# Relation attention over 16 graphs: where the mask left of the diagonal is added, and how many score banks there are

### What does this kernel compute?

```python
e_struct = einsum('bid,bjd,rd->bijr', x, x, a_rel)
tenc = cos(adj[..., None] * time_w)
e_time = einsum('bijt,rt->bijr', tenc, t_rel)
e = leaky_relu(e_struct + e_time, 0.2)
sel = take_along_axis(e, clip(adj - 1, 0, 4)[..., None], -1)[..., 0]
alpha = softmax(where((adj >= 1) & (adj <= 5), sel, -9e15), -1)
out = layernorm(x + einsum('bij,bjd->bid', alpha, x))
```

### What does the change do?

In odd batches the mask of the blocks left of the diagonal is no longer a product: once all columns before it have been read, GpSimd starts a DMA that adds `bits` (bf16) onto the stored fp32 scores, and TensorE transposes the masked block once. Even batches keep the bf16 product. The scores go through three banks in turn instead of two; the third takes the PSUM space of `ps_small`, whose small results move to `ps_o` and `ps_x`, with two new waits for that, and `batch_maximum` moves on VectorE from step 6 to the end of step 5.

```diff
+SCORE_BANKS = 3
+def score_bank(n):
+    return n % (2 * GROUPS) % SCORE_BANKS
+def bank_user(n):
+    return max(m for m in range(n - 2 * SCORE_BANKS, n) if score_bank(m) == score_bank(n))
...
-        ps_scores = psum("ps_scores", [P, 2, BANK])
+        ps_scores = psum("ps_scores", [P, SCORE_BANKS, BANK])
...
-        ps_small = psum("ps_small", [P, BANK])
...
+        def row_masked(q):
+            c, pair = q % TILES, q // PAIR
+            per_pair = HALF_TILES - 1 + c % 2
+            return (row_mask_added[c % 2], 16 * (per_pair * pair + (c + 1) // 2), 16 * per_pair)
+        def bits_used(q):
+            c = q % TILES
+            if c == 0:
+                return []
+            return [row_masked(q)] if q // TILES % 2 == 1 else [(sT_ready, q // TILES * (TILES - 1) + c, 2 * (TILES - 1))]
...
-                          (sT_ready, (j - BITS_SLOTS) // TILES * (TILES - 1) + (j - BITS_SLOTS) % TILES, 2 * (TILES - 1)))
+                          *bits_used(j - BITS_SLOTS))
...
+            def mask_row(q, loop):
+                c, half = q % TILES, q // TILES % 2
+                if c == 0 or half == 0:
+                    return
+                until_all(pool, loop, (bits_ready, q + 1, PAIR), (masked_ready, q, PAIR),
+                          (sT_ready, (q - 2) // TILES * (TILES - 1) + (q - 2) % TILES, 2 * (TILES - 1)))
+                pool.dma_start(blocks_of_row(half, c, 0, c), bits[:, q % BITS_SLOTS, 0:c * P].rearrange("p (a j) -> p a j", j=P),
+                               accum_op=ALU.add).then_inc(row_mask_added[q % 2], 16)
...
             def step(q, loop):
+                if present(q + 2, loop):
+                    mask_row(q + 2, loop)
                 if present(q + CONVERTED, loop):
                     convert(q + CONVERTED, loop)
...
-                if q % TILES == 6 and present(q + 2, loop):
-                    batch_maximum(q // TILES + 1, loop)
...
                 normaliser(q, 6, loop)
+                if q % TILES == 5 and present(q + 3, loop):
+                    batch_maximum(q // TILES + 1, loop)
...
+                if half == 1:
+                    semaphore, count, per_pair = row_masked(q)
+                    until(pe, semaphore, count, loop, per_pair)
+                    for a in range(c):
+                        last = pe.transpose(ps_sT[:, a, :], block_at(half, c, a), ident[:])
+                    last.then_inc(sT_ready, 1)
+                    return
                 until(pe, bits_ready, q + 1, loop, PAIR)
...
-                    until(pe, group_stored, n - 1, loop, 2 * GROUPS)
+                    until(pe, group_stored, bank_user(n) + 1, loop, 2 * GROUPS)
...
+                if g % TILES == (PREP + 6) % TILES:
+                    until(pe, neg_max_ready, (g - PREP) // TILES + 2, loop, 2)
...
-                until(pe, neg_max_ready, n, loop, 2)
-                pe.transpose(ps_small[:, 0:P], spread_max[:], ident[:]).then_inc(max_turned, 1)
+                until(pe, ax_lo_ready, (min(n * TILES - 4 + PREP, ALL - 2) if loop is None else n * TILES - 4 + PREP) // 2 + 1, loop, PAIR // 2)
+                pe.transpose(ps_x[:, 0, 0, :], spread_max[:], ident[:]).then_inc(max_turned, 1)
```

More of the change, by code:

```diff
@@ L187, in relation_attention @@
         g_ps_scores = ps_sT[:].rearrange("p c i -> p (c i)")
-        g_ps_pT = ps_scores[:].rearrange("p h (c i) -> p (h c) i", i=P)
+        g_ps_pT = ps_scores[:, 0:2, :].rearrange("p h (c i) -> p (h c) i", i=P)
         g_ps_o = ps_o[:, 0, 0:D]
@@ L205, in relation_attention @@
         adj_loaded = [sem(f"adj_loaded_{k}") for k in range(ADJ_SLOTS)]
+        row_mask_added = [sem(f"row_mask_added_{k}") for k in range(2)]
         mask_turned = [sem(f"mask_turned_{k}") for k in range(MASK_SLOTS)]
@@ L479, in steep_scores @@
                     act.activation(blocks_of_row(half, row, column, count),
-                                   ps_scores[:, n % 2, 0:count * P].rearrange("p (c i) -> p c i", i=P), ACT.Relu,
+                                   ps_scores[:, score_bank(n), 0:count * P].rearrange("p (c i) -> p c i", i=P), ACT.Relu,
                                    bias=steep_c[:, 0:1], scale=STEEP).then_inc(steep_ready, 1)
@@ L587, in time_terms @@
                 dve.wait_ge(c_summed, 1)
-                dve.tensor_copy(c_all[:], ps_small[:, 0:R])
-                dve.tensor_scalar(steep_c[:], ps_small[:, 0:1], STEEP, None, ALU.mult).then_inc(c_ready, 1)
+                dve.tensor_copy(c_all[:], ps_o[:, 0, 0:R])
+                dve.tensor_scalar(steep_c[:], ps_o[:, 0, 0:1], STEEP, None, ALU.mult).then_inc(c_ready, 1)
             def mask_scores(q, loop):
@@ L621, in leaky_scores @@
                     blocks = blocks_of_row(half, row, column, count)
-                    dve.tensor_tensor_reduce(out=blocks, in0=ps_scores[:, n % 2, 0:count * P].rearrange("p (c i) -> p c i", i=P),
+                    dve.tensor_tensor_reduce(out=blocks, in0=ps_scores[:, score_bank(n), 0:count * P].rearrange("p (c i) -> p c i", i=P),
                                              in1=blocks, scale=SLOPE, scalar=-3.0e38, op0=ALU.add, op1=ALU.max,
@@ L633, in batch_maximum @@
                 until(dve, max_turned, n + 1, loop, 2)
-                dve.tensor_reduce(neg_max[:, n % 2:n % 2 + 1], ps_small[:, 0:P], AX_X, ALU.max, negate=True).then_inc(neg_max_ready, 1)
+                dve.tensor_reduce(neg_max[:, n % 2:n % 2 + 1], ps_x[:, 0, 0, :], AX_X, ALU.max, negate=True).then_inc(neg_max_ready, 1)
             def invert(q, loop):
@@ L791, in _ @@
             dve.wait_ge(suspects_summed, 1)
-            dve.tensor_copy(flag[:], ps_small[0:1, 0:1]).then_inc(flag_ready, 1)
+            dve.tensor_copy(flag[:], ps_x[0:1, 0, 0, 0:1]).then_inc(flag_ready, 1)
             dve.wait_ge(flag_ready, 1)
@@ L807, in warm_up @@
                 for _ in range(count):
-                    pe.transpose(ps_small[:, 0:P], ident[:], ident[:])
+                    pe.transpose(ps_o[:, 0, 0:P], ident[:], ident[:])
             def transpose_scores(q, loop):
@@ L826, in multiply_scores @@
                     until(pe, ax_lo_ready, batch * (TILES // 2) + row // 2 + 1, loop, PAIR // 2)
-                    until(pe, group_stored, n - 1, loop, 2 * GROUPS)
+                    until(pe, group_stored, bank_user(n) + 1, loop, 2 * GROUPS)
                     width = max(count, 2) * P
-                    target = ps_scores[:, n % 2, 0:width]
+                    target = ps_scores[:, score_bank(n), 0:width]
                     columns = slice(column * P, column * P + width)
@@ L876, in step @@
                     pe.wait_ge(time_terms_ready, 1)
-                    pe.matmul(ps_small[:, 0:R], ones[0:T, :], phase[:, 3, :], start=True, stop=True).then_inc(c_summed, 1)
+                    pe.matmul(ps_o[:, 0, 0:R], ones[0:T, :], phase[:, 3, :], start=True, stop=True).then_inc(c_summed, 1)
             def general():
@@ L911, in _ @@
             pe.wait_ge(suspect_ready, 1)
-            pe.matmul(ps_small[0:1, 0:1], suspect[:, 1:2], ones[:, 0:1], start=True, stop=True).then_inc(suspects_summed, 1)
+            pe.matmul(ps_x[0:1, 0, 0, 0:1], suspect[:, 1:2], ones[:, 0:1], start=True, stop=True).then_inc(suspects_summed, 1)
             pe.wait_ge(flag_ready, 1)
```

### What does the profiler show before the change?

One profiled execution on the slowest core, in us unless ns is written; L12 is line 12 of the kernel. 1 busy time (PEld: TensorE's weight loads), 2 busy tenths in 40 slices (PEclk: granted clock), 3 DMA queues, 4 the chain that ended last, 5 costly groups with the idle time before them and its releaser, 6 DMA issues.

```text
span 733.1 us, 18746 instructions
## 1 busy us (share of the span) xinstructions
PE 699.3 (95%) x5416; PEld 667.9 (91%) x5416; DVE 623.5 (85%) x1717; ACT 528.6 (72%) x1018; POOL 449.6 (61%) x514
## 2 busy tenths in 40 slices
PE   6789999999999999999999999999999999999794
PEld 5689999999989999899998999989998999999794
DVE  4687988999979899798987999799997999998675
ACT  5577777778777787687777687777776777777563
POOL 2545667585664847467594675747666484766940
PEclk9999999999999999999999999999999999999997
DMA  4875748678585855649476594856758476575612
GB/s 129 260 230 165 198 151 225 188 193 229 156 219 168 231 193 175 209 153 257 153 219 195 156 262 144 233 175 179 225 160 237 147 211 210 159 228 152 172 41 88
DMA packets 149757, 137.00 MB, mean 187 GB/s; under 512 B 84160, under 2 KB 133312, under 8 KB 149696
## 3 DMA queue, kind: packets, MB, share of 16 engines
q1 hardware_dynamic: 148384, 136.35, 63.7%
q10 hardware_dynamic: 1312, 0.01, 0.1%
HBM read 100.67 MB, written 16.78 MB: 160 GB/s over the span
## 4 chain that ended last, share of the span: by engine, by line
PE 73%; DVE 12%; issue 8%; POOL 2%; ACT 2%; DVEq 1%; DMA 0%; SPq 0%; POOLq 0%; ACTq 0%
PE ps_o L853 38%; PE ps_scores L833 24%; PE ps_sT L818 5%; DVE pT_lo L600 4%; PE ps_x L843 3%; PE ps_sT L819 3%; DVE probs L595 2%; DVE ax_lo L609 2%; DVE leaky L622 1%; DVE y L642 1%; POOL y L411 1%; ACT leaky L479 1%; POOL bits L397 1%; POOL x_hi L403 1%; DVE xT_lo L606 1%
## 5 line engine op out<-in xcount | busy, mean ns | idle before, releaser
L853 PE MATMUL ps_o<-x_hi,pT_hi 128*128 128x258 f32 x1024 | 299.3, 292 | 4.1 <-POOL x_lo L405 4.1
L853 PE MATMUL ps_o<-x_hi,pT_lo 128*128 128x258 f32 x1024 | 290.7, 284 | 0.0
L853 PE MATMUL ps_o<-x_lo,pT_hi 128*128 128x258 f32 x1024 | 289.7, 283 | 0.0
L397 POOL TENSOR_SCALAR bits<-adj_rows 128x1024 bf16<-128x1024 int32 x128 | 137.1, 1071 | 201.3 <-PE ps_sT L819 177.2
L479 ACT ACTIVATE leaky<-ps_scores,steep_c 128x256 f32<-128x256 f32 (+2 forms) x192 | 111.8, 583 | 175.3 <-PE ps_scores L833 172.8
L853 PEld LDWEIGHTS ps_o<-x_hi,pT_hi 128*128 128x128 f32 x1024 | 194.5, 190 | 5.7 <-POOL x_lo L405 4.3
L853 PEld LDWEIGHTS ps_o<-x_lo,pT_hi 128*128 128x128 f32 x1024 | 195.0, 190 | 0.6
L853 PEld LDWEIGHTS ps_o<-x_hi,pT_lo 128*128 128x128 f32 x1024 | 194.2, 190 | 0.0
L600 DVE TENSOR_TENSOR pT_lo<-probs,pT_hi 128x1024 fp32r<-128x1024 f32 x128 | 178.9, 1397 | 7.7 <-ACT pT_hi L445 6.1
L405 POOL TENSOR_TENSOR x_lo<-x_rows,x_hi 128x256 fp32r<-128x256 f32 x128 | 147.4, 1152 | 10.7
L833 PE MATMUL ps_scores<-xT_hi,ax_hi 128*128 128x384 f32 (+2 forms) x384 | 135.0, 351 | 17.1 <-DVE maxes L622 12.1
(11 more groups left out here) (80 smaller groups left out, 944.8 us busy)
## 6 DMA issues: line engine op xcount, KB each, us to landing
adj_rows<-in_adj_dram SPq DMA_DIRECT2D x128, 512.0 KB, 3.9
x_prep<-in_x_dram SPq DMA_DIRECT2D x64, 256.0 KB, 2.9
x_rows<-in_x_dram SPq DMA_DIRECT2D x64, 256.0 KB, 2.9
out_dram<-y SPq DMA_DIRECT2D x30, 512.0 KB, 3.6
maskT<-bits SPq DMA_TRANSPOSE x128, 2.8
out_dram<-y SPq DMA_DIRECT2D x1, 768.0 KB, 3.7
out_dram<-y SPq DMA_DIRECT2D x1, 256.0 KB, 3.1
a_cols<-in_L_gnn_a_rel_dram ACTq DMA_DIRECT2D x2, 2.5 KB, 3.2
```

Source lines behind the costliest of these rows:

```text
L397: pool.tensor_scalar(bits[:, j % BITS_SLOTS, :], adj_rows[:, j % ADJ_SLOTS, :], -1.0, MASKED, ALU.add, ALU.mult).then_inc(bits_ready, 1)
L853: last = pe.matmul(ps_o[:, q % 2, 0:DS], left[:, q % 2, a, :], right[:, half, a, :], start=(a == 0 and m == 0), stop=(a == TILES - 1 and m ...
```

### How long did it take before?

| | |
|---|---|
| time, median of 3 runs | 735.64 us (734.56 to 736.34) |
| the profiled execution's own time, and its span | 734.9 us, 733.1 us |
| TensorE busy | 699.3 us, 95% |
| VectorE busy | 623.5 us, 85% |
| ScalarE busy | 528.6 us, 72% |
| GpSimd busy | 449.6 us, 61% |
| granted TensorE clock, mean | 0.99 |
| DMA: moved, largest queue's share of 16 engines | 137.00 MB, 63.7% |

### What was predicted before the run?

TensorE, busy 95% of the span, was taken to set the pace: 735.6 - 13.6 (products) - 10 (third bank) = 712 us, plus 8 us for late transfers gave 720 us, range 704 to 748 at 8 in 10.

### What happened to the run time?

The kernel now needs 3.3% more time.

The kernel after the change takes 759.53 us in the median of 4 runs (758.07 to 760.38), against 735.63 us before: 1.0329 times the time, 95% interval 1.0312 to 1.0346. It is 24 us slower, where 16 us faster was forecast.

A forecast was written before the change was run, and what follows sets the result against it.

The forecast's parts named there:

- products that are dropped: TensorE, odd batches, blocks left of the diagonal: 224 blocks lose their bf16 product, 0.06 us each, gaining 13.6 us.
- a third score bank: TensorE's score product waits 12.1 us for VectorE to release one of two banks; another bank saves some 10 us.
- late transfers: Accumulating mask transfers in odd batches may just fit about 6.5 us; some long rows arrive late, 8 us in all.
- VectorE, 85% busy, has room: VectorE, across the kernel: taken to have slack after the change, so no loss was counted for it.
- rows 4 to 7: Long rows of odd batches: in the slower case their masks each arrive some 1.5 us late, TensorE waiting 6 us a batch.
- The way to the other side: Odd batches: accumulation at half rate or worse costs 48 us against 24 gained, about 760 us; chance of slower 0.27.

### Why was the prediction wrong?

The forecast was 720 us, in a range of 704 to 748. It held a gain of 13.6 us for products that are dropped (224 of 0.06 us each, which is rather 13.4), 10 us for a third score bank, and a loss of 8 us for late transfers. The measured time was 759.5 us, against 735.6 us before.

**The main cause, and the step that failed.** The forecast counted one cost of an accumulating transfer, that it may land late, and gave the issue on GpSimd no price beyond the delay before it; "VectorE, 85% busy, has room" closed the matter. The runs put 32.4 us on starting the transfers, where nobody waits for them. With GpSimd in the order of the change but starting no transfer the kernel took 709.95 us; with the 56 transfers started, 32 KB each and onto blocks that nobody reads any more, it took 742.40 us. Growing them to up to 384 KB left it at 742.63 us. So it is not the bytes and not lateness: it comes to 0.58 us per issue (32.4 / 56). The two kernels also differ in waits on the completion of these transfers, but no wait of TensorE or GpSimd ends with one of them in the trace. The price depends on what it is measured against: with the odd products dropped, but without the waits that the change gives GpSimd, the kernel took 719.10 us, and the issues cost 23.3 us against that (0.42 us each). Even this is about the 24 us by which the change is slower, and the forecast had nothing for it.

**How it gets onto the path.** The traces show VectorE's small operations held while GpSimd issues a transfer and then converts the mask. Spreading the maximum over a tile took 1.92 us in the step where a transfer is issued, and 0.54 us in the same step without one; VectorE's busy time is 35.9 us higher with the issues (649.6 against 613.7 us), of which 27.1 us lie in three small operations that begin during an issue in most odd batches, and 10.9 us in the large one that makes the second part of the split probabilities (others are a little shorter). TensorE then waits for the second part of the split x when it turns the maximum (12.1 us in all against 1.8) and for the second part of the split probabilities (11.7 us against 1.7), and its own order passes the delay on. The 0.89 us of the issue and the stretched conversions also make GpSimd late: its split of x, awaited by TensorE for 4.2 us without transfers, is awaited for 8.5 us with them. These three waits grow by 24.6 us, of the 30.0 us by which the profiled span does. This way onto the path is read from traces and not tested by itself, and one run warns against taking a single row for the cause. When GpSimd was let start each transfer a tile step earlier, the spread of the maximum was free again and the wait for x at the turned maximum fell from 12.1 to 1.7 us, but the wait for the probabilities rose from 12.7 to 21.1 us and the kernel took 741.38 us, against 742.63 us. How the 32.4 us divide between held operations and GpSimd's lateness was not separated.

That GpSimd and VectorE stand in each other's way is in the Trainium skill, "GPSIMD Engine Reference", section "Specifications": GpSimd's interfaces to SBUF are shared with VectorE, and VectorE's operations with two SBUF inputs, or in a mode that uses two ports, contend with it. The traces agree for an 8-column product with both inputs in SBUF (1.72 us during an issue, 0.17 us when free), and for an operation with one input in PSUM, which stayed at 0.68 us. The spread of the maximum has one tile as its input (1.92 against 0.54 us); the profile does not show whether it runs in a two-port mode.

**Late transfers: right mechanism, too small.** The forecast had 8 us. Once TensorE waits for real targets the time rises by a further 16.9 us, from 742.6 to 759.5 us. In the trace of the change TensorE waits 31.4 us for the transfers. With the transfers aimed where nobody waits that wait is gone, but 10.6 us more of waiting for the second part of the probabilities and 8.8 us more for that of x appear, as TensorE meets them sooner. In all TensorE is not busy for 63.6 us with awaited transfers and 52.6 us without; the other 6.4 us are busy time, of the same instructions (694.9 against 688.5 us). Part of it is the clock, how much was not measured: after such idle spells the granted clock stood at 0.50 (1.2 GHz) for some 3 us, and four transposes took 0.85 instead of 0.44 us. The forecast expected rows 4 to 7 to be late. In fact the waits of a middle odd batch fall on rows 2, 3 and 7 (0.89, 1.70 and 0.68 us), and 9.7 of the 31.4 us on the last odd batch alone. The 448 KB transfer landed in 5.5 us, 384 KB in 4.3, and row 3's 192 KB in 7.4 us. Where in the batch a transfer falls counts for more than its size: while row 3's was under way the DMA engines' busy share was 1.0 to 1.2, with loads and transposes of the mask beside it, and with every transfer cut to 32 KB row 3's still took 5.5 to 6.4 us in six of eight batches, row 6's 2.2 to 2.7. With 64 KB per awaited transfer they landed in 3.7 us in the median and the time was 747.6 us.

**The gains: of the right kind, and a third too large.** The third bank brought 6.8 us, not 10: of the 17.1 us that the score product's row shows as idle before the change, 12.1 us are waits for a bank, and freeing TensorE of them left it to wait for the second part of the split probabilities (5.7 us). Leaving out the 224 products brought 10.4 us, not 13.6. Both were read from TensorE's rows alone, and waits for VectorE came up behind (for those probabilities 10.0 us once the products were dropped). A gain that nobody forecast stood beside them: the waits that the change gives GpSimd made the kernel without transfers another 9.1 to 10.1 us faster.

**The way to the other side** that the forecast named gave 760 us, and the time is 759.5 us, but for another reason: it had accumulation at half rate, and 6 us of waiting for rows 4 to 7 in each odd batch. The wait measured is 31.4 us in all, 3.9 us an odd batch, and the greater part of the loss (32.4 of the 49.6 us between 709.95 and 759.53 us) has no transfer awaited in it. A number that comes true does not carry its mechanism with it.

### What carries over to other kernels?

A transfer issued from GpSimd had three prices here: its landing, its 0.9 us on GpSimd's queue, and what VectorE loses while it is issued. The second and third together cost 23 to 32 us, more than the 16.9 us of the first. The third has no row of its own: it hides in the mean duration of VectorE's small operations. To price them, time the kernel with the transfers aimed where nobody waits, and once more with the waits but without them. When two engines are 85% and 95% busy, a saving on the second can be worth less than its products' time, here 17 us where rows added up to 24, until the order of a third engine was changed with it.

### What did the runs show of the hardware?

- Three small VectorE operations with inputs in SBUF that began during GpSimd's issue of a transfer lasted until about the end of the GpSimd operation behind it: a spread over 128 columns 1.92 us instead of 0.54, an 8-column product 1.73 us and an 8-column shift of integers 1.85 us, which take 0.17 and 0.16 us when free. Not every operation is held: the scaling of one column of sums began during an issue 16 times and took 0.15 us. Beside a conversion on GpSimd alone the 8-column product took 0.84 to 0.86 us.
- An accumulating transfer from bf16 onto fp32 within SBUF landed in 3.6 us at 32 KB, 3.7 at 64 KB and 5.5 us at 448 KB, on engines otherwise two thirds busy: medians, the first two from kernels in which every transfer had that size. In the kernel of the change 64 KB took 4.2 us and 192 KB 7.4. The Trainium skill, "DMA: Bandwidth & Descriptors", section "Anatomy of one DMA — SWDGE (gpsimd) path", fits a transfer issued by GpSimd with a fixed part of about 2.0 us plus the bytes at 436 GB/s; for 32 KB and 448 KB that is an estimated 2.1 and 3.1 us. The medians are 1.5 and 2.4 us above that. Where other traffic was low it is nearly met: row 6's 32 KB landed in 2.2 us in six of eight batches, in one of them at a DMA share of 0.41; row 3's, at 1.19, took 6.1 us.
- Making GpSimd wait, before it converts, for VectorE's reading of the column before (and for the mask bits and TensorE's row before last) made the kernel without the odd masks 10 us faster (719.1 to 709.0 us) with nothing else changed. VectorE's busy time fell from 618.0 to 614.1 us and TensorE's wait for the second part of the split probabilities from 10.0 to 1.8 us. Why this phase suits the two engines better was not tried.
